# A normalised attention step over streamed chunks: five slab buffers and ten ring places in place of six and five

## The diff under test

The slab gets five buffers in place of six and the ring ten places in place of five, which takes the same memory. Statistics are taken slab by slab, so that there are 2,560 instructions of 180 columns in place of 1,280 of 360, and each slab has its own first step (`STATS_FROM`). A slab buffer is free as soon as its own statistics are done. The ring runs on across batches. After the store of a chunk the queue waits for that same store, refills its place, and only then issues the slab load, which now starts at the 12th chunk of a batch rather than the 10th.

```diff
-SLAB_BUFS = 6
-PAIRS = SLABS // 2
+SLAB_BUFS = 5
...
-XBUFS = 5
+XBUFS = 10
+AHEAD_FROM = 12
...
-STATS_STEPS = 134
+STATS_FROM = (0, 13, 28, 43, 58, 71, 84, 97, 109, 122, 134)
...
-            return x_sb[:, (a - HELD) % XBUFS, :]
+            return x_sb[:, (b * AGAIN + a - HELD) % XBUFS, :]
...
                 if a < HELD:
                     if b + 1 < B:
-                        load_piece(b + 1, 3 + a // SLAB_CHUNKS, a % SLAB_CHUNKS)
+                        load_piece(b + 1, HELD_FROM - SLAB_BUFS + a // SLAB_CHUNKS, a % SLAB_CHUNKS)
                 else:
-                    nxt = a - HELD + XBUFS
-                    if nxt < AGAIN:
-                        load_again(b, nxt)
-                    elif b + 1 < B:
-                        load_again(b + 1, nxt - AGAIN)
+                    load_again(b * AGAIN + a - HELD + XBUFS)
 
             def load_ahead(b, a):
 
-                at = a - 2 * SLAB_CHUNKS
-                if at < 0 or at >= 7 * SLAB_CHUNKS:
+                at = a - AHEAD_FROM
+                if at < 0 or at >= HELD_FROM * SLAB_CHUNKS:
                     return
-                j, i = 6 + at // SLAB_CHUNKS, at % SLAB_CHUNKS
+                j, i = SLAB_BUFS + at // SLAB_CHUNKS, at % SLAB_CHUNKS
...
                 if i == 0:
-                    wait_pair(b + 1, (j - SLAB_BUFS) // 2)
+                    wait_used(b + 1, j - SLAB_BUFS)
                 load_piece(to, j % SLABS, i)
...
                              chunk_place(b, a)).then_inc(out_stored[w % 2], 16)
+                wait_stored(w)
+                refill(w)
                 load_ahead(b, a)
-                if w > 0:
-                    wait_stored(w - 1)
-                    refill(w - 1)
-            wait_stored(B * CHUNKS - 1)
...
-            def pair_stats(b, p, group):
-
-                first = (SLABS * b + 2 * p) % SLAB_BUFS
+            def slab_stats(b, j, group):
                 if group == 0:
-                    for j in (2 * p, 2 * p + 1):
-                        turn = (SLABS * b + j) // SLAB_BUFS + 1
-                        dve.wait_ge(slab_loaded[(SLABS * b + j) % SLAB_BUFS], 16 * SLAB_CHUNKS * turn)
-                view = slab[:, first:first + 2].rearrange("p s i (t g e) -> p (s i t) g e", g=NG, e=CW)
-                done = dve.bn_stats(stats[:, group, p, :], view[:, :, group, :])
+                    dve.wait_ge(slab_loaded[j % SLAB_BUFS], 16 * SLAB_CHUNKS * (b * 2 + j // SLAB_BUFS + 1))
+                view = slab[:, j % SLAB_BUFS].rearrange("p i (t g e) -> p (i t) g e", g=NG, e=CW)
+                done = dve.bn_stats(stats[:, group, j, :], view[:, :, group, :])
...
-                lo, hi = (PAIRS * NG * i // STATS_STEPS for i in (k, k + 1))
-                return [divmod(i, NG) for i in range(lo, hi)]
+                j = max(i for i in range(SLABS) if STATS_FROM[i] <= k)
+                at, span = k - STATS_FROM[j], STATS_FROM[j + 1] - STATS_FROM[j]
+                return [(j, group) for group in range(NG * at // span, NG * (at + 1) // span)]
...
-                for p, group in due[:1]:
-                    pair_stats(b + 1, p, group)
+                for j, group in due[:1]:
+                    slab_stats(b + 1, j, group)
                 shift(g)
                 if g >= RECIP_LAG:
                     reciprocal(g - RECIP_LAG)
-                for p, group in due[1:]:
-                    pair_stats(b + 1, p, group)
+                for j, group in due[1:]:
+                    slab_stats(b + 1, j, group)
```

More of the change, by code:

```diff
@@ L46, in program @@
     assert tokens == P * CHUNKS * CHUNK_T
-    assert AGAIN % XBUFS == 0 and SLABS + SLAB_BUFS >= HELD_FROM + SLABS - HELD_FROM
+    assert SLABS == 2 * SLAB_BUFS
     CW = C // NG
@@ L50, in program @@
     inv_sqrt_d = float(C) ** -0.5
-    half_count = 2 * SLAB_CHUNKS * CHUNK_T * CW // 2
-    means = PAIRS * 2
+    half_count = SLAB_CHUNKS * CHUNK_T * CW // 2
+    means = SLABS * 2
     G = B * STEPS
@@ L87, in program @@
         bias_sb = sb("bias_sb", [P, K])
-        stats = sb("stats", [P, NG, PAIRS, 6])
+        stats = sb("stats", [P, NG, SLABS, 6])
         mean_sum = sb("mean_sum", [P, NG])
@@ L124, in program @@
         slab_loaded = [sem(f"slab_loaded{i}") for i in range(SLAB_BUFS)]
-        pair_used = sem("pair_used")
+        slab_used = sem("slab_used")
         consts_loaded = sem("consts_loaded")
@@ L147, in chunk_place @@
             if a < HELD:
-                return slab[:, (SLABS * b + HELD_FROM + a // SLAB_CHUNKS) % SLAB_BUFS, a % SLAB_CHUNKS, :]
-            return x_sb[:, (a - HELD) % XBUFS, :]
+                return slab[:, (HELD_FROM + a // SLAB_CHUNKS) % SLAB_BUFS, a % SLAB_CHUNKS, :]
+            return x_sb[:, (b * AGAIN + a - HELD) % XBUFS, :]
         def group_columns(g):
@@ L161, in load_piece, with wait_used, load_again @@
             def load_piece(b, j, i):
-                buf = (SLABS * b + j) % SLAB_BUFS
+                buf = j % SLAB_BUFS
                 sp.dma_start(slab[:, buf, i, :],
                              x_chunks[b * CHUNKS + j * SLAB_CHUNKS + i]).then_inc(slab_loaded[buf], 16)
[L166 to L170, removed]
+            def wait_used(b, j):
+                sp.wait_ge(slab_used, b * SLABS + j + 1)
+            def load_again(r):
+                b, i = divmod(r, AGAIN)
+                if b < B:
+                    sp.dma_start(x_sb[:, r % XBUFS, :], x_chunks[b * CHUNKS + i]).then_inc(x_loaded[r % XBUFS], 16)
             def wait_stored(w):
@@ L175, in _ @@
             for j in range(SLABS):
-                if j >= SLAB_BUFS and j % 2 == 0:
-                    wait_pair(0, (j - SLAB_BUFS) // 2)
+                if j >= SLAB_BUFS:
+                    wait_used(0, j - SLAB_BUFS)
                 for i in range(SLAB_CHUNKS):
@@ L180, in _ @@
             for i in range(XBUFS):
[L181 to L184, removed]
+                load_again(i)
+            for j in range(HELD_FROM - SLAB_BUFS):
+                wait_used(0, j + SLAB_BUFS)
                 for i in range(SLAB_CHUNKS):
@@ L312, in _ @@
             dve.tensor_scalar(bias_c[:, :], turn_ps[:, 0, K:2 * K], inv_sqrt_d, None, ALU.mult).then_inc(set_dve, 1)
-            def pair_stats(b, p, group):
-                first = (SLABS * b + 2 * p) % SLAB_BUFS
+            def slab_stats(b, j, group):
                 if group == 0:
-                    for j in (2 * p, 2 * p + 1):
-                        turn = (SLABS * b + j) // SLAB_BUFS + 1
-                        dve.wait_ge(slab_loaded[(SLABS * b + j) % SLAB_BUFS], 16 * SLAB_CHUNKS * turn)
-                view = slab[:, first:first + 2].rearrange("p s i (t g e) -> p (s i t) g e", g=NG, e=CW)
-                done = dve.bn_stats(stats[:, group, p, :], view[:, :, group, :])
+                    dve.wait_ge(slab_loaded[j % SLAB_BUFS], 16 * SLAB_CHUNKS * (b * 2 + j // SLAB_BUFS + 1))
+                view = slab[:, j % SLAB_BUFS].rearrange("p i (t g e) -> p (i t) g e", g=NG, e=CW)
+                done = dve.bn_stats(stats[:, group, j, :], view[:, :, group, :])
                 if group == NG - 1:
-                    done.then_inc(pair_used, 1)
+                    done.then_inc(slab_used, 1)
             part = stats[:, :, :, :].rearrange("p g s (h f) -> p g (s h) f", f=3)
@@ L336, in sum_of_means @@
             def sum_of_means(b):
-                dve.wait_ge(pair_used, (b + 1) * PAIRS)
+                dve.wait_ge(slab_used, (b + 1) * SLABS)
                 link(b, 1, dve.tensor_reduce(mean_sum[:, :], part[:, :, :, 1], AX_X, ALU.add))
@@ L386, in stats_due @@
             def stats_due(b, k):
-                if b + 1 >= B or k >= STATS_STEPS:
+                if b + 1 >= B or k >= STATS_FROM[SLABS]:
                     return []
-                lo, hi = (PAIRS * NG * i // STATS_STEPS for i in (k, k + 1))
-                return [divmod(i, NG) for i in range(lo, hi)]
-            for p in range(PAIRS):
+                j = max(i for i in range(SLABS) if STATS_FROM[i] <= k)
+                at, span = k - STATS_FROM[j], STATS_FROM[j + 1] - STATS_FROM[j]
+                return [(j, group) for group in range(NG * at // span, NG * (at + 1) // span)]
+            for j in range(SLABS):
                 for group in range(NG):
-                    pair_stats(0, p, group)
+                    slab_stats(0, j, group)
             sum_of_means(0)
@@ L467, in turn_x @@
                 if a >= HELD and k % GROUP_CHUNK == 0:
-                    i = a - HELD
-                    pe.wait_ge(x_loaded[i % XBUFS], (b * (AGAIN // XBUFS) + i // XBUFS + 1) * 16)
+                    r = b * AGAIN + a - HELD
+                    pe.wait_ge(x_loaded[r % XBUFS], (r // XBUFS + 1) * 16)
                 wait_group(pe, x_cols, g - BANKS)
```

## What the kernel has to compute

```python
def _gn(v, G=32, eps=1e-5):            # over all tokens of a batch, 4 channels a group
    g = v.reshape(B_, H_, W_, G, C_ // G)
    m = jnp.mean(g, axis=(1, 2, 4), keepdims=True)
    s = jnp.var(g, axis=(1, 2, 4), keepdims=True)
    return ((g - m) / jnp.sqrt(s + eps)).reshape(v.shape)

def _L0_conv_ref(X, pattern, Wq, bq, Wk, bk):
    pat_k = pattern @ Wk.T + bk                                   # 128 patterns
    qry = jnp.einsum('bnld,ed->bnle', X, Wq) + bq
    weight = jnp.einsum('kd,bnld->bnlk', pat_k, qry) / sqrt(128)
    weight = softmax(weight, axis=3)
    return jnp.einsum('bnlk,kd->bnld', weight, pattern)

x = x + _L0_conv_ref(_gn(x), pattern, Wq, bq, Wk, bk)
```

## Where the time went without the edit

| | before |
|---|---|
| median of 3 runs | 2606.86 us (2602.36 to 3651.98) |
| the profiled execution's own time | 2595.96 us |
| its span | 2594.3 us |
| TensorE matmul busy | 2434.8 us (94%) |
| VectorE busy | 2223.4 us (86%) |
| ScalarE busy | 2068.4 us (80%) |
| GpSimd busy | 1226.9 us (47%) |
| HBM read, written | 401.28 MB, 235.93 MB |
| idle time before the transposes of ring tiles, put down to ring loads | 46.8 us |
| granted TensorE clock | 0.999 |

### One profiled run, no edit

One profiled execution on the slowest core, in us unless ns is written; L12 is line 12 of the kernel. 1 busy time (PEld: TensorE's weight loads), 2 busy tenths in 40 slices (PEclk: granted clock), 3 DMA queues, 4 the chain that ended last, 5 costly groups with the idle time before them and its releaser, 6 DMA issues.

```text
span 2594.3 us, 72624 instructions
## 1 busy us (share of the span) xinstructions
PE 2434.8 (94%) x21672; PEld 2410.9 (93%) x21672; DVE 2223.4 (86%) x10958; ACT 2068.4 (80%) x6001; POOL 1226.9 (47%) x1241
## 2 busy tenths in 40 slices
PE   0499999999999999999999999999999999999998
PEld 0499999999999999999999999999999999999998
DVE  6898888988888888988889888898988988977776
ACT  0388888878888887888878888888888888888887
POOL 0144445544544445444455444544445544555454
PEclk9999999999999999999999999999999999999999
DMA  9767885777857887578875788668886687542554
GB/s 390 284 224 276 281 283 207 243 275 273 280 198 252 279 277 262 201 259 280 285 248 197 279 279 282 236 213 282 290 277 212 226 286 246 197 156 109 196 199 176
DMA packets 156622, 641.91 MB, mean 247 GB/s; under 512 B 17616, under 2 KB 18000, under 8 KB 156240
## 3 DMA queue, kind: packets, MB, share of 16 engines
q1 hardware_dynamic: 155520, 637.08, 70.2%
q10 hardware_dynamic: 720, 0.20, 0.0%
HBM read 401.28 MB, written 235.93 MB: 246 GB/s over the span
## 4 chain that ended last, share of the span: by engine, by line
PE 62%; DMA 20%; ACT 5%; POOL 5%; SPq 4%; DVE 2%; issue 2%; ACTq 0%; POOLq 0%; DVEq 0%
PE logit_ps L490 20%; PE mix_ps L505 20%; DMA x_sb<-in_x_dram 17%; PE xT_ps L473 11%; PE turn_ps L498 10%; POOL x_sb L264 4%; ACT y_sb L284 4%; SPq L163 3%; DMA slab<-in_x_dram 3%; ACT xT_sb L277 1%; DVE stats L322 1%; SPq L217 1%; DVE logit_ps L368 0%; DVE shift_sb L375 0%; POOL spread L239 0%
## 5 line engine op out<-in xcount | busy, mean ns | idle before, releaser
L264 POOL TENSOR_TENSOR x_sb<-x_sb,y_sb 128x384 f32<-128x384 f32 x840 | 841.8, 1003 | 878.2 <-ACT y_sb L284 877.5
L368 DVE CUSTOM_DVE_ANT_0 logit_ps<-logit_ps,bias_sb 128x128 f32<-128x128 f32 x3600 | 952.0, 320 | 280.5 <-PE logit_ps L490 266.7
L284 ACT ACTIVATE y_sb<-mix_ps,rsum 128x128 f32<-128x128 f32 x3600 | 1056.9, 366 | 50.4 <-DVE rsum L384 26.8
L490 PE MATMUL logit_ps<-M_sb,xT_sb 128*128 128x128 f32 x7200 | 1003.8, 276 | 8.2 <-DVE shift_sb L375 8.2
L505 PE MATMUL mix_ps<-pat_aug,prob_sb 128*128 128x129 f32 x7200 | 1001.8, 275 | 2.7 <-ACT prob_sb L291 2.7
L277 ACT ACTIVATE xT_sb<-xT_ps 128x384 f32<-128x384 f32 x1200 | 588.7, 491 | 465.2 <-PE xT_ps L473 449.6
L490 PEld LDWEIGHTS logit_ps<-M_sb,xT_sb 128*128 128x128 f32 x7200 | 899.8, 192 | 10.5 <-DVE shift_sb L375 10.1
L505 PEld LDWEIGHTS mix_ps<-pat_aug,prob_sb 128*128 128x128 f32 x7200 | 898.7, 192 | 4.8 <-ACT y_sb L284 4.0
L322 DVE BATCH_NORM_STATS2 stats<-slab 128x6 f32<-128x360 f32 x1280 | 659.0, 525 | 22.2 <-DMA slab<-in_x_dram 22.2
L375 DVE TENSOR_TENSOR shift_sb<-logit_ps,top 128x384 f32<-128x384 f32 x1200 | 653.0, 544 | 28.3 <-DVE top L368 0.9
L291 ACT ACTIVATE prob_sb<-turn_ps 128x384 f32<-128x384 f32 x1200 | 601.1, 501 | 2.0 <-PE turn_ps L498 1.2
(11 more groups left out here) (43 smaller groups left out, 72.2 us busy)
## 6 DMA issues: line engine op xcount, KB each, us to landing
slab<-in_x_dram SPq DMA_DIRECT2D x400, 576.0 KB, 5.4
x_sb<-in_x_dram SPq DMA_DIRECT2D x280, 576.0 KB, 5.9
out_dram<-x_sb SPq DMA_DIRECT2D x280, 576.0 KB, 3.2
out_dram<-slab SPq DMA_DIRECT2D x120, 576.0 KB, 3.2
Wk_sb<-in_L_conv_Wk_dram ACTq DMA_DIRECT2D x1, 64.0 KB, 4.6
pat_aug<-in_L_conv_pattern_dram ACTq DMA_DIRECT2D x1, 64.0 KB, 5.7
Wq_sb<-in_L_conv_Wq_dram ACTq DMA_DIRECT2D x1, 64.0 KB, 6.9
bq_sb<-in_L_conv_bq_dram ACTq DMA_DIRECT2D x1, 0.5 KB, 9.0
```

What stands on the lines that cost most here:

```text
L264: pool.tensor_tensor(group_columns(g), group_columns(g), y_sb[:, g % RING, :], ALU.add).then_inc(added, 1)
L284: last = act.activation(tile(y_sb, g % RING, t), tile(mix_ps, g % BANKS, t, C, W1), ACT.Copy, scale=rsum[:, g % RING, t:t + 1])
L368: last = dve.tensor_tensor_reduce(own, own, bias_sb[:, :], 1.0, LOWEST, ALU.add, ALU.max, top[:, g % RING, t:t + 1])
L490: last = pe.matmul(tile(logit_ps, g % BANKS, t), tile(xT_sb, g % RING, t), M_sb[:, b % 2, :], start=True, stop=True)
```

## A guess before measuring

TensorE was taken to set the pace, VectorE close behind: steps with and without statistics sum to 2425 us against 2500 before, a gain of 75 us, of which 57 was kept; predicted 2550 us, range 2500 to 2630.

## Timing with the edit

The edit cost 15.4% of the run time.

| | before | after |
|---|---|---|
| median | 2604.61 us | 3001.45 us |
| ratio after to before | | 1.1544, 95% interval 1.1495 to 1.1593 |
| span of the profiled execution | 2594.3 us | 2996.5 us |
| TensorE busy | 2434.8 us (94%) | 2501.0 us (83%) |
| TensorE's waits for ring loads | 46.8 us | none |

A forecast was written before the change was run, and what follows sets the result against it.

The forecast's parts named there:

- this danger: SyncE's queue, waiting for each store before the refill, can't keep up: 6.6 us a chunk against 6.1, 2672 us; slower 0.17.
- The price: Chunk with two loads and a store: 5.1 us transfer plus about 1.5 us without flow; 122 us over 245 chunks.
- The absorbing: In the store queue, extra ring places and chunks with one load should absorb most of the lag, 122 us in all.
- the ring waits: TensorE's waits for ring loads, idle 2.15 us in 60, expected to vanish with ten places giving some 60 us.
- the slab stage: While tiles come from the slab, TensorE never idles at 1.985 us a step; 840 ring steps at that save 118 us.
- The start: The kernel's start should not move, as many columns go through VectorE there; no size in us given.
- 0.29 us for a statistics instruction of half the width: On VectorE, estimated for 180 columns by interpolation: 0.69 us of statistics a step in place of 0.52.
- a step at 2.03 us: VectorE's load was taken to set 2.03 us for the 938 steps with statistics, 1.99 for the other 262.

## Review

### Why the prediction was wrong

The prediction was 2550 us (2500 to 2630); the kernel takes 3001 us.

**The main cause.** The order of one queue, that of SyncE: store a chunk, wait until that same store has landed, and only then issue the refill of its ring place and the load of the next batch's slab. The next store follows right behind those two loads, so its landing comes after theirs, and the transfers stand still from its last bytes to the first bytes of the next load. A chunk with two loads takes 7.94 us that way, where TensorE wants one in about 6.0. With the slab load moved ahead of the wait, so that one load lies behind the store, and all else kept, the kernel took 2577.18 us, and where chunks have two loads the slices of 0.25 us without a byte fell from 132 of 800 to 1. With the old order put back and everything else of the change kept the kernel took 2520.66 us; with the new order alone put into the kernel before it took 2965.26 us in its one execution. So the order costs 481 us in the changed kernel (3001 - 2521) and 360 us in the kernel before (2965 - 2605), and the rest of the change, with the old order, gains 84 us.

**The step that failed.** The prediction named this danger and priced it at 6.6 us a chunk, from 5.1 us of transfer and 1.5 us in which nothing flows, against 6.1 us that the engines need, 2672 us in all; it then set it aside: "The ring's extra places and the chunks with one load should absorb most of that lag." Both halves were wrong.

- The price: a chunk with two loads takes 7.94 us, a lag of 1.98 us behind TensorE's 5.96 in place of 0.5, over 245 chunks 485 us in place of 122. The 1.5 us in which nothing flows were near: 1.3 us a chunk are without a byte, about 0.5 us from the last bytes to the issue of the next load and 0.8 us from there to its first byte, and another 0.5 us is nearly empty. What was mis-sized most is the transfer: the 1.77 MB take 7.94 - 1.3 = 6.6 us from first byte to last, not 5.1, which had been taken at 282/0.81 = 348 GB/s from the kernel before. With the old order back the same quotient is 297/0.85 = 349 GB/s, in the changed kernel 224/0.72 = 311. Why each burst runs slower, beyond its nearly empty edges, was not tested.
- The absorbing: the chunks with one load take 6.25 us, also above 6.0 us, so the queue catches up nowhere, and a lag that returns with every chunk outlasts any number of buffers. The ten places did their part, TensorE no longer waits for ring loads at all. The slabs have no such depth, and VectorE waited 451 us for them. The queue's rate had to be compared with TensorE's, and not the lag with the places.

The Trainium skill, DMA: Bandwidth & Descriptors, section "Anatomy of one DMA — SWDGE (gpsimd) path", gives a DMA a fixed cost of about 2.0 us, most of it the receipt that the last byte has landed. The page's figure is for another path than SyncE's queue. What the trace shows is of that order but less, 1.3 us without a byte in each cycle and 1.8 us with the nearly empty slices. The receipt by itself stands in no line of these traces.

**What was right.** More places end the ring waits, and TensorE then goes at its pace of the slab stage: 1.989 us a step in the ring stage of the kernel with the old order, where 1.985 was taken as the bound. The start was said not to move, and TensorE's wait for the first statistics grew by only 5 us, from 75.6 to 80.8.

**What was mis-sized.** VectorE was charged 0.29 us for a statistics instruction of half the width and was expected to hold a step at 2.03 us. It takes 0.26 us, and with the old order in the queue VectorE is busy 95.05 us of 100 and TensorE does not wait for it: 2.39 instructions a step in place of 1.19 raise VectorE's busy time in all from 2223.4 to 2285.2 us and cost no time. So even without the loss in the queue the forecast of 2550 us would have been 29 us above the 2521 us measured.

**The clock is an effect.** The mean granted clock fell from 0.999 to 0.929, and with the old order it was 0.999 again. Three windows around one wait of VectorE for a slab show the order of events, in the changed kernel. The columns are the stretch in us, the busy us (and instructions) of TensorE's matmuls, its weight loads, VectorE, ScalarE and GpSimd, then the granted clock, the DMA share and GB/s:

```profile
1127.00:1130.00 3.00, 1.73 (x16) 1.49 (x14) 0.00 (x0) 0.32 (x1) 0.18 (x1) 1.00 0.98 339
1130.00:1133.00 3.00, 0.00 (x0) 0.00 (x0) 0.00 (x0) 0.00 (x0) 0.00 (x0) 0.97 0.08 28
1133.00:1136.00 3.00, 0.00 (x0) 0.00 (x0) 0.00 (x0) 0.00 (x0) 0.00 (x0) 0.50 0.85 224
```

TensorE stops first, at full clock (2.4 GHz), and the clock goes to its half (1.2 GHz) after it has stood. The kernel before with the new order had a clock of 0.971 and was nearly as slow. TensorE's busy time is 2501.0 us, against 2410.1 with the old order; what these slower matmuls cost beside the waits was not measured apart.

### What to carry to other kernels

A queue that issues in order and waits for its own last transfer is a loop, and its period is a full round trip: price it as transfer time plus the stretch in which nothing is queued, and hold that against the rate at which the engines want work. More buffers help against a late transfer, not against a period that is too long. If a wait for a store has to stand in a queue of loads, let it be for an older store, or put a load behind the store first; here that is the difference between 3001 us and 2521 or 2577 us for the same bytes.

### What was not expected of the hardware

The same 1.77 MB a chunk went at 224 GB/s or at 297 GB/s only by where one wait stood. In the kernel with one load in front of the wait, one slice of 800 was without traffic where a chunk has two loads, although the queue waited 1711 us for stores in all: a waiting queue and idle transfers are two things, and the busy share of the transfers tells which of the two there is. Idle transfers cost time only where the loads are late: with the old order 79 of the 200 slices from 1040 to 1090 us, where a chunk has one load, are empty, and TensorE is busy throughout. And an instruction that does half the columns held VectorE for 0.26 us where the full one held it for 0.44, so that doubling their number to 2,560 went with only 62 us more of VectorE's busy time.
